# Expert layer with its hidden features on the partitions, and each tile's weights copied to a fixed block

### What does this kernel compute?

```python
logits = xf @ gate_w + gate_b
scores = softmax(logits)
top_vals, top_idx = top_k(scores, 2)
cw = (one_hot(top_idx, 16) * top_vals[..., None]).sum(axis=1)
h = einsum('td,edh->teh', xf, w1) + b1      # w1, w3: 16 x 128 x 176
g = einsum('td,edh->teh', xf, w3) + b3
a = silu(h) * g
y = einsum('teh,ehd,te->td', a, w2, cw) + cw @ b2
z = silu(xf @ sw1 + sb1) * (xf @ sw3 + sb3) @ sw2 + sb2
out = y + z
```

### What does the change do?

`w1`, `w3` and their biases are stored for each expert as one row of 372 numbers on each partition: 128 + 128 columns of the first features, 112 columns that hold the last 48 features of both (with a gap of 16), and four bias columns. For each tile, VectorE copies the left 186 numbers and ScalarE the right 186 to one of three fixed blocks, each after reading the expert's number itself. TensorE takes the weights from that block as the stationary side and the transposed tokens as the moving side, in three matmuls of 128 columns, so the hidden features come out on the partitions. The two transposes of the product and their ScalarE copy are gone. The biases enter as per-partition scalars, in ScalarE's silu (now two activations) and in two VectorE operations that add and multiply. The transposed tokens, the hidden products and the outputs have 1, 2 and 1 places in PSUM, where each had 2. The bias rows that were broadcast to all partitions at loading are replaced by single columns of 4-byte elements.

```diff
@@ -38,6 +38,9 @@
 ...
 ROW = D + 2
+LOW = 64
+HIDDEN = 2 * P + LOW + FH
+WROW = HIDDEN + 4
 def semaphores(nc, ctx, phase, names):
@@ -496,8 +499,7 @@
 ...
         return ctx.enter_context(nc.sbuf_tensor(name, shape, dt))
-    keep.w13 = sb("w13", [P, E, 2, F])
-    keep.b13 = sb("b13", [P, E, 2, F])
+    keep.w13 = sb("w13", [P, E, WROW])
     keep.w2 = sb("w2", [P, E, 2, D])
@@ -529,13 +531,15 @@
 ...
     for e in (slice(0, half), slice(half, E)):
-        out += [(keep.w13[:, e, 0, :], dram["w1"][e].rearrange("e d f -> d e f")),
-                (keep.w13[:, e, 1, :], dram["w3"][e].rearrange("e d f -> d e f")),
-                (keep.b13[:, e, 0, :], dram["b1"][e].partition_broadcast(P)),
-                (keep.b13[:, e, 1, :], dram["b3"][e].partition_broadcast(P)),
+        for i, (w, bias, lo) in enumerate((("w1", "b1", 0), ("w3", "b3", LOW))):
+            out += [(keep.w13[:, e, i * P:(i + 1) * P], dram[w][e, :, 0:P].rearrange("e d f -> d e f")),
+                    (keep.w13[:, e, 2 * P + lo:2 * P + lo + FH], dram[w][e, :, P:F].rearrange("e d f -> d e f")),
+                    (keep.w13[:, e, HIDDEN + i], dram[bias][e, 0:P].rearrange("e f -> f e")),
+                    (keep.w13[lo:lo + FH, e, HIDDEN + 2 + i], dram[bias][e, P:F].rearrange("e f -> f e"))]
+        out += [
                 (keep.w2[:, e, 0, :], dram["w2"][e, 0:P, :].rearrange("e f d -> f e d")),
-                (keep.w2[0:FH, e, 1, :], dram["w2"][e, P:F, :].rearrange("e f d -> f e d")),
-                (keep.w2[FH:FH + 1, e, 1, :], dram["b2"][e].unsqueeze(0))]
+                (keep.w2[LOW:LOW + FH, e, 1, :], dram["w2"][e, P:F, :].rearrange("e f d -> f e d")),
+                (keep.w2[LOW + FH:LOW + FH + 1, e, 1, :], dram["b2"][e].unsqueeze(0))]
     out += [(slots[IDLE:SLOTS].rearrange("(a b) c -> a (b c)", a=P), dram["slot_rows"][E * P:].rearrange("(a b) c -> a (b c)", a=P))]
@@ -716,14 +720,17 @@
 ...
                 if u == 0:
-                    sp.wait_ge(s["w2_zero"], 1)
-                sp.dma_start(to, src).then_inc(s["loaded"], 16)
+                    sp.wait_ge(s["w2_zero"], 3)
+                with nc.allow_non_contiguous_dma(reason="expert biases, one column each"):
+                    sp.dma_start(to, src).then_inc(s["loaded"], 16)
         sp.wait_ge(s["loaded"], 16 * len(loads))
 ...
     def _(pool):
+        nc.gpsimd.memset(keep.w13[:, :, 2 * P + FH:2 * P + LOW], 0.0).then_inc(s["w2_zero"], 1)
+        nc.gpsimd.memset(keep.w13[:, :, HIDDEN:WROW], 0.0).then_inc(s["w2_zero"], 1)
         nc.gpsimd.memset(keep.w2[:, :, 1, :], 0.0).then_inc(s["w2_zero"], 1)
-        pool.wait_ge(s["w2_zero"], 1)
+        pool.wait_ge(s["w2_zero"], 3)
         nc.gpsimd.memset(maskneg[:, :], 0.0).then_inc(s["mx_chain"], 1)
@@ -1370,6 +1377,8 @@
 XS_RING = 12
+W_RING = 3
+W_CUT = WROW // 2
 Y_RING = 4
@@ -1380,16 +1389,15 @@
 ...
     xs = sb("xs", [P, XS_RING, ROW])
-    xsT = sb("xsT", [P, 3, P])
-    hg = sb("hg", [P, 2, 2 * F])
-    act_h = sb("act_h", [P, 2, F])
-    a = sb("a", [P, 2, 2 * P])
-    aT = sb("aT", [P, 2, 2 * P])
+    w13 = sb("w13", [P, W_RING, WROW])
+    xsT = sb("xsT", [P, 2, P])
+    sil = sb("sil", [P, 2, 2, P])
+    aT = sb("aT", [P, 2, 2, P])
     y = sb("y", [P, Y_RING, D])
 ...
     ps = ctx.enter_context(nc.psum_tensor(tag + "ps", [P, 8, 512], F32))
-    s = semaphores(nc, ctx, tag + "expert", "chain xs0 xs1 xs2 xs3 xs4 xs5 xs6 xs7 xs8 xs9 xs10 xs11 xT_ps xT h hg act_h a aT_ps aT "
-             "y_ps y sent0 sent1 sent2 sent3 back0 back1 back2 back3 summed combined")
+    s = semaphores(nc, ctx, tag + "expert", "xs0 xs1 xs2 xs3 xs4 xs5 xs6 xs7 xs8 xs9 xs10 xs11 ready xT_ps xT h sil a "
+             "w_left w_right y_ps y sent0 sent1 sent2 sent3 back0 back1 back2 back3 summed combined")
     xs_in = [s[f"xs{r}"] for r in range(XS_RING)]
@@ -1438,62 +1446,69 @@
 ...
     def _(pe):
-        which = {0: nc.tensor.value_load(keep.expert[0:1, 0:1], min_val=0, max_val=E - 1)}
-        for i in range(N + 5):
+        which = {}
+        w2 = keep.w2[:, :, :, :].rearrange("p e c d -> p (e c d)")
+        pe.wait_ge(s["ready"], 1)
+        for i in range(N + 3):
             if i < N:
                 pe.wait_ge(xs_in[i % XS_RING], 16 * (i // XS_RING + 1))
-                if i >= 2:
-                    pe.wait_ge(s["xT"], i - 1)
-                nc.tensor.transpose(ps[:, i % 2, 0:P], xs[:, i % XS_RING, 0:D], keep.ident[:, :]).then_inc(s["xT_ps"], 1)
-            if 2 <= i < N + 2:
-                j = i - 2
-                e = which[j]
+                if i >= 1:
+                    pe.wait_ge(s["xT"], i)
+                nc.tensor.transpose(ps[:, 0, 0:P], xs[:, i % XS_RING, 0:D], keep.ident[:, :]).then_inc(s["xT_ps"], 1)
+            if 1 <= i <= N:
+                j = i - 1
+                pe.wait_ge(s["w_left"], j + 1)
+                pe.wait_ge(s["w_right"], j + 1)
                 pe.wait_ge(s["xT"], j + 1)
                 if j >= 2:
-                    pe.wait_ge(s["hg"], j - 1)
-                w = keep.w13[:, :, :, :].rearrange("p e i f -> p (e i f)")[:, bass.ds(e * (2 * F), 2 * F)]
-                nc.tensor.matmul(ps[:, 2 + j % 2, 0:2 * F], xsT[:, j % 3, :], w, start=True, stop=True).then_inc(s["h"], 1)
-                if j + 1 < N:
-                    which[j + 1] = nc.tensor.value_load(keep.expert[0:1, j + 1:j + 2], min_val=0, max_val=E - 1)
-            if 4 <= i < N + 4:
-                j = i - 4
+                    pe.wait_ge(s["a"], j - 1)
+                w = w13[:, j % W_RING, :]
+                h = ps[:, 2 + 3 * (j % 2):5 + 3 * (j % 2), 0:P]
+                nc.tensor.matmul(h[:, 0, :], w[:, 0:P], xsT[:, j % 2, :], start=True, stop=True)
+                nc.tensor.matmul(h[0:LOW + FH, 2, :], w[:, 2 * P:HIDDEN], xsT[:, j % 2, :], start=True, stop=True)
+                nc.tensor.matmul(h[:, 1, :], w[:, P:2 * P], xsT[:, j % 2, :], start=True, stop=True).then_inc(s["h"], 1)
+                which[j] = nc.tensor.value_load(keep.expert[0:1, j:j + 1], min_val=0, max_val=E - 1)
+            if 3 <= i:
+                j = i - 3
+                e = which.pop(j)
                 pe.wait_ge(s["a"], j + 1)
-                if j >= 2:
-                    pe.wait_ge(s["aT"], j - 1)
+                if j >= 1:
+                    pe.wait_ge(s["y"], j)
                 for c in range(2):
-                    mm = nc.tensor.transpose(ps[:, 4 + j % 2, c * P:(c + 1) * P], a[:, j % 2, c * P:(c + 1) * P], keep.ident[:, :])
-                mm.then_inc(s["aT_ps"], 1)
-            if 5 <= i:
-                j = i - 5
-                e = which.pop(j)
-                pe.wait_ge(s["aT"], j + 1)
-                if j >= 2:
-                    pe.wait_ge(s["y"], j - 1)
-                for c in range(2):
-                    w = keep.w2[:, :, :, :].rearrange("p e c d -> p (e c d)")[:, bass.ds(e * (2 * D) + c * D, D)]
-                    mm = nc.tensor.matmul(ps[:, 6 + j % 2, 0:D], aT[:, j % 2, c * P:(c + 1) * P], w, start=(c == 0), stop=(c == 1))
+                    mm = nc.tensor.matmul(ps[:, 1, 0:D], aT[:, j % 2, c, :], w2[:, bass.ds(e * (2 * D) + c * D, D)],
+                                          start=(c == 0), stop=(c == 1))
                 mm.then_inc(s["y_ps"], 1)
 ...
     def _(act):
-        for i in range(N + 4):
+        stored = keep.w13[:, :, :].rearrange("p e f -> p (e f)")
+
+        def right_half(i):
+            if i >= W_RING:
+                act.wait_ge(s["a"], i - W_RING + 1)
+            e = nc.scalar.value_load(keep.expert[0:1, i:i + 1], min_val=0, max_val=E - 1)
+            nc.scalar.copy(w13[:, i % W_RING, W_CUT:WROW], stored[:, bass.ds(e * WROW + W_CUT, WROW - W_CUT)]).then_inc(s["w_right"], 1)
+
+        right_half(0)
+        for i in range(N + 1):
+            if i + 1 < N:
+                right_half(i + 1)
             if i < N:
                 act.wait_ge(s["xT_ps"], i + 1)
-                if i >= 3:
-                    act.wait_ge(s["h"], i - 2)
-                nc.scalar.copy(xsT[:, i % 3, :], ps[:, i % 2, 0:P]).then_inc(s["xT"], 1)
-            if 2 <= i < N + 2:
-                j = i - 2
-                act.wait_ge(s["hg"], j + 1)
+                if i >= 2:
+                    act.wait_ge(s["h"], i - 1)
+                nc.scalar.copy(xsT[:, i % 2, :], ps[:, 0, 0:P]).then_inc(s["xT"], 1)
+            if 1 <= i:
+                j = i - 1
+                act.wait_ge(s["h"], j + 1)
                 if j >= 2:
                     act.wait_ge(s["a"], j - 1)
-                nc.scalar.activation(act_h[:, j % 2, :], hg[:, j % 2, 0:F], ACT.Silu).then_inc(s["act_h"], 1)
-            if 4 <= i:
-                j = i - 4
-                act.wait_ge(s["aT_ps"], j + 1)
-                if j >= 2:
-                    act.wait_ge(s["y_ps"], j - 1)
-                nc.scalar.copy(aT[:, j % 2, :], ps[:, 4 + j % 2, 0:2 * P]).then_inc(s["aT"], 1)
+                bias = w13[:, j % W_RING, HIDDEN:WROW]
+                act.wait_ge(s["w_left"], j + 1)
```

(59 more changed lines are left out.)

### What does the profiler show before the change?

The page is one execution under the profiler, slowest core; times in us unless marked ns, Lnnn a source line. Parts: engine busy times, 40 slices in busy tenths (PEclk is TensorE's granted clock), DMA queues, the critical chain, the costliest instruction groups (busy, mean ns, idle before and its releaser), DMA issues. The chain is left out here.

```text
span 1290.7 us, 23507 instructions
## 1 busy us (share of the span) xinstructions
PE 1062.6 (82%) x6680; PEld 585.1 (45%) x6680; DVE 891.7 (69%) x2533; ACT 619.4 (48%) x1301; POOL 451.6 (35%) x556
## 2 busy tenths in 40 slices
PE   4766589999999999999868984999457599489991
PEld 3444234444444444444255652666333466356660
DVE  4899588888888888888065672777463666457772
ACT  5654126666666666666726521554240265135540
POOL 1155211122222222111202773666510057636664
PEclk9677569999999999999987996999875699889996
DMA  2013323222343233220000131333400011223326
GB/s 79 13 62 101 88 51 73 41 61 62 63 87 60 49 69 66 61 61 18 11 3 15 54 84 51 88 88 87 148 20 0 1 36 53 78 69 87 90 78 207
DMA packets 85222, 81.05 MB, mean 63 GB/s; under 512 B 15093, under 2 KB 70694, under 8 KB 85066
## 3 DMA queue, kind: packets, MB, share of 16 engines
q1 hardware_dynamic: 75626, 60.00, 19.4%
q0 software_dynamic: 9216, 19.02, 4.6%
q10 hardware_dynamic: 256, 0.53, 0.2%
HBM read 51.65 MB, written 30.59 MB: 64 GB/s over the span
## 5 line engine op out<-in xcount | busy, mean ns | idle before, releaser
L896 DVE TENSOR_REDUCE b_mx<-b_ps_sm 128x1 f32<-128x512 f32 (+3 forms) x768 | 379.7, 550 | 64.2 <-PE b_ps_sm L812 36.3
L775 ACT ACTIVATE b_probs<-b_ps_sm 128x1024 f32<-128x1024 f32 (+3 forms) x384 | 290.8, 808 | 196.6 <-PE b_ps_sm L850 195.9
L828 PE MATMUL b_ps_o<-b_probs,v 128*9 128x512 f32 (+3 forms) x1536 | 161.4, 493 | 0.5 <-POOL b_probs L756 0.3
L756 POOL TENSOR_SCALAR_AFFINE_SELECT b_probs<-b_probs 128x512 f32<-128x512 f32 x128 | 81.5, 636 | 202.4 <-ACT b_probs L775 202.4
L808 PE MATMUL b_ps_sm<-b_k_stack,b_q_stack 72*128 72x512 bf16 (+1 forms) x480 | 143.9, 340 | 1.2
L812 PE MATMUL b_ps_sm<-b_maskneg,b_ident_b 128*128 128x128 bf16 x512 | 114.7, 229 | 0.0
L850 PE MATMUL b_ps_sm<-b_q_stack,b_k_stack 75*128 75x512 bf16 (+1 forms) x480 | 110.6, 327 | 0.0
L1141 POOL DMA_INDIRECT slots<-f2rows,f2slot x64 | 63.3, 989 | 120.4 <-ACT f2rows L1225 101.2
L1432 POOL DMA_INDIRECT parted<-f1e_y,f1e_xs x80 | 76.6, 958 | 63.7 <-DVE f1e_y L1529 62.8
L1432 POOL DMA_INDIRECT parted<-f2e_y,f2e_xs x80 | 76.7, 958 | 63.5 <-DVE f2e_y L1529 62.6
L808 PE MATMUL b_ps_sm<-k_stack,q_stack 72*128 72x512 bf16 (+3 forms) x288 | 89.7, 361 | 10.8 <-POOL b_maskneg L730 9.8
(11 more groups left out here) (310 smaller groups left out, 2014.9 us busy)
## 6 DMA issues: line engine op xcount, KB each, us to landing
b_k_stack<-k_parts SPq DMA_DIRECT2D x30, 192.0 KB
b_q_stack<-q_parts SPq DMA_DIRECT2D x90, 64.0 KB
f1e_xs<-slots SPq DMA_DIRECT2D x80, 65.0 KB, 1.9
f2e_xs<-slots SPq DMA_DIRECT2D x80, 65.0 KB, 1.8
f1e_back<-parted SPq DMA_DIRECT2D x4, 1024.0 KB, 9.1
f2e_back<-parted SPq DMA_DIRECT2D x4, 1024.0 KB, 9.1
k_stack<-k_parts SPq DMA_DIRECT2D x18, 192.0 KB
q_stack<-q_parts SPq DMA_DIRECT2D x54, 64.0 KB
```

The lines of the kernel that those rows point to most:

```text
L756: nc.gpsimd.affine_select(out=blk, in_=blk, compare_op=ALU.is_ge, fill=0.0, base=0, pattern=[[0, G], [1, P]], channel_multiplier=-1).then_ ...
L775: nc.scalar.activation(probs[:, i % 3, 2 * hp:2 * hp + 2, 0:w], ps_s[:, hp, :, 0:w], ACT.Exp, scale=SCALE).then_inc(s["exp"], 1)
L828: mm = nc.tensor.matmul(ps_o[32 * j:32 * j + HD + 1, lo - hf * HALFQ:HALFQ], keep.v[:, b * NT + kb, g * G + j, :], probs[:, i % 3, j, 0:w] ...
L896: nc.vector.tensor_reduce(mx[:, u % 2, c // HALFQ, j * NT + qt:j * NT + qt + 1], ps_sm[:, bank_of[at], 0:keys], AX_X, ALU.max).then_inc(s[ ...
```

### How fast was the old version?

| | before |
|---|---|
| median of 3 executions | 1292.72 us |
| profiled execution, span | 1290.7 us |
| TensorE matmul busy, whole span | 1062.6 us, 82% |
| VectorE busy | 891.7 us, 69% |
| ScalarE busy | 619.4 us, 48% |
| GpSimd busy | 451.6 us, 35% |
| 1190 to 1220 us (inside the second expert layer): matmul / VectorE / ScalarE / GpSimd busy of 30 us | 30.00 / 22.04 / 15.49 / 18.81 us |
| matmul instructions in these 30 us, granted clock | 177, 1.00 |

### Did it help?

Slower: a run takes 9.0% more time than it did.

The changed kernel takes 1409.24 us (1408.74 to 1411.58, four executions) against 1292.76 us for the kernel before on the same chip: 1.0901 times as long, 95% interval 1.0886 to 1.0917, or 116.5 us more. The forecast was slower, 1352 us with a range of 1318 to 1385 us; the direction was right and the size was about half of what came.

A forecast was written before the change was run, and what follows sets the result against it. A ScalarE-VectorE loop was taken to bound each tile: silu, two products, two copies and register read sum to 2.04 us, taken as 1.9; 0.38 us more for 160 tiles, +61 us, gives 1352 us, range 1318 to 1385.

The forecast's parts named there:

- That TensorE would no longer set the tile: Steady part of both expert layers: TensorE's sum becomes 0.11 + 0.78 + 0.52 = 1.41 us; something else decides.
- The loop between ScalarE and VectorE: Each expert tile: ScalarE's half copy waits for VectorE's product of tile i-2; durations sum to 2.04 us, taken as 1.9.
- The silu: ScalarE's first silu of a tile, in series with copies and products: 0.27 us.
- The register read: ScalarE's read of the expert number, behind the wait and so not hidden: 0.35 + 0.19 us a tile.
- The two products: VectorE's two products of a tile, in series after the first silu: 0.345 us each.
- The cut for overlap: Neighbouring operations start some 0.08 us before the shown end of the one ahead, so 2.04 us becomes 1.9.
- That all else fits beside the loop: VectorE's half copy, register read and output scaling fit beside ScalarE's part of the loop, adding nothing.
- The loads of the weights in finer pieces: Loads during attention become more finely chopped but lie on no visible path; counted as nothing.
- The strongest way to the other side: Copies and register reads overlap the loop fully; TensorE alone sets the tile, 0.1 us shorter, about 1277 us; faster: chance 0.07.
- its four terms for the kernel before: TensorE's work per tile before: transpose 0.11, hidden matmul 0.59, two transposes back 0.25, output matmuls 0.52 us.

### Why was the prediction wrong in size and right in direction?

**The main cause.** The change put two series of waits side by side, each of which needs about 2.2 us for every tile, where the tile took 1.51 us. The longer one sets the steady tile: 0.75 us more for each of 160 tiles is 120 us, against 116.5 us measured. In it, since there are only three weight blocks, ScalarE's copy of half the weights waits for the product of a tile whose silu ScalarE has only just issued (2.26 us). In the other, a single PSUM place for the outputs and two places for the products tie the output matmuls, both products and the output scaling into one round (2.20 us). With six weight blocks and two output places, and every copy and register read kept, the kernel took 1271.85 us against the changed kernel's 1409.24 us. Either edit alone left it at 1396.54 and 1403.67 us.

**That TensorE would no longer set the tile: right.** The prediction said that TensorE's own sum would be 1.41 us and something else would decide. In the changed kernel TensorE was busy for 24 of 30 us. Where both series were cut, TensorE was full and its sum was 0.11 + 3 x 0.22 + 0.61 = 1.38 us. That this is so near to 1.41 is luck in part: the three matmuls of 128 columns cost 0.66 us, not the predicted 0.78, and the output matmuls 0.61 us, not 0.52.

**The loop between ScalarE and VectorE: the right mechanism, mis-sized.** This is the step that failed. The prediction summed one tile's series as silu 0.27, two products 0.69, half copy and token copy 0.54, register read 0.54, in all 2.04 us, and cut it to 1.9 us since neighbouring operations overlap. The trace has 2.26 us. Term by term:

- The silu, 0.18 us too small. The prediction took a token copy's 0.27 us for it. From the silu's start to the first product it is 0.45 us: silu with its bias is shown for 0.37 us, and the hand-over to VectorE, which the prediction put at nothing, adds 0.08. The trace of the kernel before already had a silu that was shown for 0.35 us, and this line was not used:

```profile
L1490 ACT ACTIVATE f2e_act_h<-f2e_hg 128x176 f32<-128x176 f32 x67 | 23.4, 350 | 51.7 <-DVE f2e_hg L1515 50.9 <-issue 0.8
```

- The register read, 0.11 us too small. The prediction took VectorE's 0.35 + 0.19 us. On ScalarE the read itself is less, 0.28 + 0.15 us, but from the end of the second product to the start of the half copy it is 0.65 us, the rest being small queue steps and the gaps between them.
- The two products, 0.05 us too small: 0.74 us. They started 0.37 us apart, against 0.26 us for neighbours on VectorE before the change. With the 48-row part moved to partition 0 (the second hidden part left out of the result) they started 0.27 us apart, and the kernel took 1390.18 us, 19.1 us less.
- The cut for overlap, 0.14 us, is nearly what the trace has, 0.12, but by luck. The prediction granted the overlap to all neighbours, and it came only between ScalarE's own operations: from the half copy's start to the silu's it is 0.42 us and not 0.54. Where the series changes engine, the next step comes after the shown end: the second product ends at 1274.25 us and ScalarE's read begins at 1274.27 us. The Trainium skill, in "Perfetto Trace Analysis", section "DVE / Act Engine Instruction (TENSOR_ADD, Activation, etc)", has the shown end at the acknowledged write and the semaphore's spreading after it; the 0.02 us here agrees.

The missing 0.36 us a tile (0.18 + 0.11 + 0.05 + 0.02; 2.26 against 1.9), times 160 tiles, is 58 us, about the distance between 1352 and 1409 us.

**That all else fits beside the loop: wrong, but with little effect on this time.** The prediction looked at VectorE's other work and not at the places in PSUM and SBUF, and so missed the second series of 2.20 us, 0.06 us shorter than the first. With the outputs given two places and all else kept, the steady tile stayed at 2.25 us and the kernel got 5.6 us shorter, for the most part in the last tiles of each layer, where no weights are left to copy. But the second series decides what a repair is worth: with ScalarE's register read moved ahead of its wait the kernel took 1398.26 us, with six weight blocks 1396.54 us, each only 11 to 13 us better. The third narrowed buffer, the single PSUM place for the transposed tokens, is kept in the kernel with both series cut, whose tile takes 1.39 us, so it isn't a cause. The loads of the weights in finer pieces were put at nothing, and the traces agree: the first layer's first output is scaled at 800.4 us, and at 800.5 us before the change.

**The volume of the copies isn't the main cost.** With both copies cut from 186 to 8 numbers the kernel still took 1398.27 us. With both series cut and full copies, ScalarE was busy for 26.3 of 30 us and VectorE for 26.1: there the copies are hidden behind a full TensorE.

**The strongest way to the other side** (TensorE alone sets the tile, about 1277 us) didn't come in the changed kernel, but is what the kernel with both series cut did, at 1271.85 us. The prediction's 0.1 us a tile set its sum of 1.41 us against the whole tile of 1.52, while its four terms for the kernel before add up to 1.47 us; measured it is 1.39 against 1.51. With six weight blocks and two output places the new layout is thus 1.8% faster than the kernel before (ratio 0.9825, interval 0.9808 to 0.9841); the changed kernel's buffers hid it.

### What carries over to other kernels?

For each buffer that a change adds or narrows, follow one place around: who frees it, and what that engine has queued ahead of the freeing operation. If the round closes within one tile, its full length, hand-overs included, is a lower bound on the tile's time, and the sign is that no engine is full (here TensorE was busy for 24, VectorE for 17 and ScalarE for 15 of 30 us). Add up all such rounds before choosing a repair, since cutting one of two nearly equal ones shows almost nothing: here 12.7 and 5.6 us apart, 137.4 us together.

### What was not expected of the hardware?

- **A jump of start partition ends the overlap of neighbours.** VectorE operations of 128 columns on partitions 0 and up started 0.25 to 0.27 us apart, shown for 0.33 to 0.35 us each; going from partition 0 to 64 and back they started 0.37 and 0.39 us apart. The Trainium skill, in "VectorE: DVE Perf Modes", section "Two Vector instructions with no wait between them", says that an instruction whose inputs or output start in another quadrant of 32 partitions than the ones ahead is held until all earlier ones have finished. The trace agrees: the second product started 0.02 us after the shown end of the first. Here each of the pairs also has a semaphore wait between them, but the run with everything at partition 0 has these waits too. ScalarE's two silu activations did the same: 0.39 us apart with the output moving to partition 64, 0.27 us apart without.
- **Reading a number from SBUF into a register holds an engine's queue for half a microsecond.** On ScalarE it was 0.277 + 0.147 us, on VectorE 0.303 + 0.190 us, each plus a small check and gaps. It is hidden where the queue can run ahead of the engine: with six weight blocks VectorE's read began at 1292.70 us, while its two products ran from 1292.53 to 1293.25 us. Behind a wait on a fresh result it is not: in the changed kernel ScalarE's half copy started 0.65 us after the product.
